# The second batch row's attention, too, in whole fp32 products, with new orders for all engines

**Trace summary.** One profiled execution on the slowest core, in us unless ns is written; L12 is line 12 of the kernel. 1 busy time (PEld: TensorE's weight loads), 2 busy tenths in 40 slices (PEclk: granted clock), 3 DMA queues, 4 the chain that ended last, 5 costly groups with the idle time before them and its releaser, 6 DMA issues.

```text
span 259.1 us, 5044 instructions
## 1 busy us (share of the span) xinstructions
PE 249.9 (96%) x1928; PEld 235.5 (91%) x1928; DVE 161.7 (62%) x342; ACT 113.5 (44%) x233; POOL 134.8 (52%) x158
## 2 busy tenths in 40 slices
PE   7889999999999999999999999999999989999994
PEld 7775767899999999999999999999999989999994
DVE  3446889989766686458684785467356655544223
ACT  2434655472644625563456165160754235413410
POOL 2289992350638625755447176652754337743241
PEclk9677999999999999999999999999999999999999
DMA  5999140002000010010004000010002101010011
GB/s 153 338 397 376 67 164 20 4 0 43 1 3 0 3 42 0 3 41 4 0 10 114 0 3 0 4 22 21 0 1 62 62 3 40 1 43 0 3 40 40
DMA packets 11614, 13.77 MB, mean 53 GB/s; under 512 B 1476, under 2 KB 9924, under 8 KB 11336
## 3 DMA queue, kind: packets, MB, share of 16 engines
q1 hardware_dynamic: 11592, 13.47, 16.2%
HBM read 9.65 MB, written 2.11 MB: 45 GB/s over the span
## 4 chain that ended last, share of the span: by engine, by line
PE 88%; DVE 4%; issue 2%; DMA 2%; ACT 1%; SPq 1%; POOL 1%; DVEq 0%; ACTq 0%
PE pu L369 34%; PE pacc L369 16%; PE pa L369 7%; PE pheads L369 7%; PE pb L369 5%; PE pheads L376 3%; PE pheads L520 2%; PE pheads L481 2%; DMA raw_qkvg<-w_qkvg 2%; PE pb L456 2%; PE pheads L522 2%; PE pheads L509 1%; PE pa L376 1%; PE pacc L408 1%; PE pstate L369 1%
## 5 line engine op out<-in xcount | busy, mean ns | idle before, releaser
L369 PE MATMUL pu<-h_hi,w_hi 128*128 128x256 f32 x256 | 73.3, 286 | 0.0
L369 PE MATMUL pu<-h_hi,w_lo 128*128 128x256 f32 x256 | 72.4, 283 | 0.0
L369 PE MATMUL pu<-h_lo,w_hi 128*128 128x256 f32 x256 | 72.4, 283 | 0.0
L976 POOL TENSOR_TENSOR hid_lo<-hid,hid_hi 128x512 fp32r<-128x512 f32 x31 | 40.0, 1294 | 40.8 <-ACT hid_hi L909 40.7
L369 PEld LDWEIGHTS pu<-h_hi,w_hi 128*128 128x128 f32 x256 | 49.1, 192 | 0.6
L369 PEld LDWEIGHTS pu<-h_lo,w_hi 128*128 128x128 f32 x256 | 49.1, 192 | 0.2
L369 PEld LDWEIGHTS pu<-h_hi,w_lo 128*128 128x128 f32 x256 | 49.0, 192 | 0.0
L904 ACT ACTIVATE silu<-pu 128x512 f32<-128x512 f32 x32 | 18.9, 592 | 41.2 <-PE pu L369 41.0
L757 DVE TENSOR_TENSOR hid<-silu,pu 128x512 f32<-128x512 f32 x32 | 21.8, 683 | 22.2 <-PE pu L369 11.7
L369 PE MATMUL pacc<-w_hi,hid_hi 128*128 128x256 f32 x120 | 35.1, 293 | 0.1
L369 PE MATMUL pacc<-w_hi,hid_lo 128*128 128x256 f32 x120 | 33.9, 283 | 0.0
(11 more groups left out here) (147 smaller groups left out, 590.8 us busy)
## 6 DMA issues: line engine op xcount, KB each, us to landing
raw<-w SPq DMA_DIRECT2D x4, 512.0 KB, 10.3
out<-xres SPq DMA_DIRECT2D x7, 256.0 KB, 2.4
xres<-x SPq DMA_DIRECT2D x1, 1536.0 KB, 14.6
qb<-qkt SPq DMA_DIRECT2D x24, 64.0 KB, 2.1
raw_w<-w SPq DMA_DIRECT2D x1, 1024.0 KB, 8.3
wmod_sb<-wmod SPq DMA_DIRECT2D x1, 1024.0 KB, 10.3
gates<-gate_dram SPq DMA_DIRECT2D x1, 1024.0 KB
xres<-x SPq DMA_DIRECT2D x2, 256.0 KB, 4.5
```

Of the source, the lines that this page charges most:

```text
L369: mm = pe.matmul(ps, a, c, start=start and n == 0, stop=stop and n == len(ops) - 1, skip_group_check=True)
L976: pool.tensor_tensor(hid_lo[:, k % 2], hid32[:, k % 2], hid_hi[:, k % 2].bitcast(F32), ALU.subtract).then_inc(p_hid.sem, 1)
```

**Timings so far.**

| What | Before |
|---|---|
| median of 3 runs | 261.36 us |
| profiled execution, its time / its span | 261.26 us / 259.1 us |
| mean granted TensorE clock | 0.978 |
| TensorE matmul busy | 249.9 us (96%), x1928 |
| VectorE busy | 161.7 us (62%), x342 |
| ScalarE busy | 113.5 us (44%), x233 |
| GpSimd busy | 134.8 us (52%), x158 |
| TensorE share of the chain that ended last | 88% |

**Computes.**

```python
mod = (silu(c) @ wmod).reshape(4, 6, 1, -1)
h = layernorm(x) * (1 + ca) + sa
q, k = rope(h @ Wq.T), rope(h @ Wk.T); v = h @ Wv.T
o = retention(q, k, v)              # causal scores with decay, plus the state carried along N
o = o * rsqrt(mean(o * o) + EPS) * gnorm_w
x = x + ga * ((o * silu(h @ Wg.T)) @ Wo.T)
h = layernorm(x) * (1 + cb) + sb
x = x + gb * (fwht(silu(h @ W1.T) * (h @ W3.T)) @ W2.T)
```

**Patch.** LIGHT goes from 2 to 4, so units 2 and 3 take the branches that units 0 and 1 took: their v, q, k, state and scores are neither rounded to hi nor given a lo, and their products are direct fp32 ones. The order lists of SyncE, TensorE, VectorE, ScalarE and GpSimd are all replaced. The core of the diff, with the first lines of each list:

```diff
--- before.py
+++ after.py
@@ -23,7 +23,7 @@
 E_BUFS = 3
 FLY_OUT = 5
 WARM = 18
-LIGHT = 2
+LIGHT = 4
 PW = HID // PIECES
 GW = 2 * B * D // P
 EPS = 1e-5
@@ -53,56 +53,55 @@
 
 ORDERS = {
     "SP": steps(
-        "0:rows 0:rows.1 0:rows.2 0:rows.3 1:qb 2:qb 3:qb 4:qb 5:qb 0:out 1:out 6:qb 7:qb 2:out 3:out 4:out 5:out "
+        "0:rows 0:rows.1 0:rows.2 0:rows.3 1:qb 2:qb 3:qb 4:qb 5:qb 6:qb 7:qb 0:out 1:out 2:out 3:out 4:out 5:out "
         "6:out 7:out"),
     "PE": steps(
-        "0:cols 0:ht 0:fill.12 0:qk 0:vg 0:qkt 0:vg.1 0:cols.1 1:ht 0:sc 0:rows 0:st 1:qk 0:o 0:o.1 1:vg 1:vg.1 "
-        "0:st.1 0:had 0:yt 1:qkt 2:ht 0:had.1 0:proj 0:had.2 2:vg 2:qk 1:st 0:had.3 0:h2t 2:vg.1 1:sc 2:qkt 0:up "
-        "1:o 1:o.1 3:ht 0:up.1 2:st 1:yt 0:down 3:qk 1:proj 3:vg 0:up.2 0:up.3 1:h2t 3:vg.1 3:qkt 0:down.1 2:sc "
-        "1:up 2:o 2:o.1 0:down.2 2:st.1 0:down.3 1:up.1 2:yt 4:ht 1:up.2 2:proj 1:up.3 4:qk 4:vg 3:st 2:h2t "
...
-        "5:down.1 7:sc 6:up 7:o 7:o.1 6:up.1 5:down.2 5:down.3 7:yt 6:up.2 7:proj 6:down 6:up.3 6:down.1 7:h2t "
-        "6:down.2 6:down.3 7:up 7:up.1 7:up.2 7:down 7:up.3 7:down.1 7:down.2 7:down.3"),
+        "0:cols 0:ht 0:vg 0:qk 0:vg.1 0:cols.1 0:qkt 1:ht 0:st 0:rows 0:sc 1:qk 1:vg 0:o 0:o.1 1:vg.1 0:st.1 "
+        "0:had 2:ht 0:had.1 0:had.2 0:yt 1:qkt 2:vg 0:proj 2:vg.1 2:qk 0:had.3 3:ht 1:st 0:h2t 0:fill.12 1:sc "
+        "0:up 1:o 1:o.1 3:vg 2:qkt 2:st 0:up.1 1:yt 0:up.2 1:proj 3:vg.1 3:qk 0:up.3 1:h2t 2:st.1 0:down 2:sc "
+        "0:down.1 4:ht 0:down.2 2:o 2:o.1 0:down.3 1:up 2:yt 1:up.1 3:qkt 2:proj 3:st 4:vg 4:qk 1:up.2 2:h2t "
...
+        "5:down 5:down.1 7:o 7:o.1 6:up 6:up.1 7:yt 5:down.2 5:down.3 7:proj 6:up.2 6:up.3 7:h2t 6:down 6:down.1 "
+        "7:up 6:down.2 6:down.3 7:up.1 7:up.2 7:down 7:up.3 7:down.1 7:down.2 7:down.3"),
     "DVE": steps(
-        "0:stats 0:norm 0:cols 0:wqk 0:hlo 1:stats 0:rope 0:qb 1:norm 0:sc 0:sc.1 0:cols.1 1:hlo 2:stats 0:st "
-        "3:stats 0:ss 1:rope 0:ss.1 0:rows 2:norm 0:y 0:y.1 0:wo 0:st.1 0:ytlo 4:stats 0:w13 2:hlo 0:proj 0:w2 "
...
+        "0:stats 0:norm 0:cols 1:stats 0:hlo 0:wqk 1:norm 0:rope 0:cols.1 0:qb 1:hlo 2:stats 0:sc 0:sc.1 1:rope "
+        "0:st 3:stats 4:stats 0:ss 0:ss.1 0:rows 2:norm 0:y 0:st.1 0:y.1 2:hlo 0:wo 0:ytlo 0:w2 0:w2.1 3:norm "
...
     "ACT": steps(
-        "0:wqk 0:h 0:wvg 0:vg 0:qkt 0:qb 0:wo 0:kspl 0:vg.1 1:h 0:rows 0:w13 0:w13.1 0:ss 0:w13.2 0:ss.1 1:vg "
-        "1:vg.1 0:yt 2:h 1:kspl 1:qkt 0:w2 0:w2.1 0:w2.2 2:vg 0:h2 2:vg.1 2:kspl 0:up 1:ss 0:hid 0:w2.3 1:ss.1 "
...
+        "0:wvg 0:wqk 0:h 0:vg 0:vg.1 0:kspl 0:qb 1:h 0:qkt 0:rows 1:vg 0:wo 0:w13 0:ss 0:ss.1 0:w13.1 1:vg.1 2:h "
+        "0:yt 0:w2 0:w2.1 1:qkt 2:vg 2:vg.1 0:w2.2 0:w13.2 1:kspl 0:w2.3 0:h2 3:h 1:ss 2:kspl 0:w13.3 1:ss.1 0:up "
...
     "POOL": steps(
-        "0:stats 0:wvg 1:stats 0:rope 0:w2r 0:w2r.1 2:stats 0:w2r.2 0:ss 0:ss.1 1:rope 0:w2r.3 3:stats 0:proj "
-        "2:rope 2:kspl 1:ss 1:ss.1 0:hid 1:proj 3:rope 0:hid.1 4:stats 2:st 0:hid.2 0:hid.3 2:ss 2:ss.1 5:stats "
...
+        "0:stats 0:wvg 1:stats 0:w2r 0:rope 0:w2r.1 2:stats 0:w2r.2 0:w2r.3 0:ss 0:ss.1 1:rope 3:stats 0:proj "
+        "2:rope 1:ss 4:stats 1:ss.1 0:hid 0:hid.1 1:proj 0:hid.2 3:rope 0:hid.3 2:ss 2:ss.1 1:hid 1:hid.1 2:proj "
...
```

**Predicted.** TensorE was taken to set the end, with time won or lost in its own work and its idle or slow stretches. 0.5 + 1.3 + 1.0 - 1.0 = +1.8 us on 261.36 gave 263.2 us, range 260.2 to 265.6.

**After the run.** The edit cost 0.63% of the run time.

| | Before | After |
|---|---|---|
| median of 6 runs | 261.01 us (260.10 to 261.88) | 262.70 us (261.91 to 263.07) |
| profiled execution, its time / its span | 261.26 / 259.1 us | 262.77 / 260.7 us |
| TensorE matmuls | 249.9 us busy, x1928 | 249.3 us, x1914 |
| VectorE, ScalarE, GpSimd busy | 161.7, 113.5, 134.8 us | 156.9, 108.5, 128.9 us |

The ratio of after to before is 1.0063, 95% interval 1.0037 to 1.0089: slower by about 1.65 us. The other three engines lost some 16 us of work together, and the kernel did not get faster.

A forecast was written before the change was run, and what follows sets the result against it.

The forecast's parts named there:

- the filler: Twelve dummy products, now between unit 0's second transposition and first up-projection, where TensorE had real work: about 1.3 us more.
- the products: Direct fp32 products in units 2 and 3: scores add 0.3 us, state and output products 0.2 us, together 0.5 us.
- the start: v and gate ahead of q and k: h begins some 2 us later, no filler bridges the gap; 1 us on the end.
- the tail: The new order of the kernel's tail may give 1 us back.
- TensorE sets the end: TensorE fills 45 to 60 us at full clock; work spared on the other three engines should buy almost nothing by itself.
- the rest: State and output products look nearly alike in both forms; 0.2 us more allowed for them.
- a wait that exists anyway: Rival: filler falls into an existing wait, new orders close the start's gaps and keep the clock up; 259.8 us, faster 0.22.
- another GpSimd step: At the start, GpSimd does a Hadamard step of W2 ahead of unit 0's rope; counted within the start's 1 us.

**Why the prediction came out right, and which of its terms did not.**

The kernel became slower by 0.63% (262.70 against 261.01 us, 1.65 us by the ratio), and the prediction said 263.2 us, slower. That its sum came close is luck in part: of its four terms the filler was 1.3 us too high, the products 0.46 us and the start 0.94 us too low, and these errors cancel (the fourth, the tail, was off by 0.3 us).

The main cause is in two parts: the direct products, about 1.0 us, which the timed runs show, and the new orders, about 0.6 us net, which only the traces show. Direct fp32 products cost TensorE more time than products of halves: with LIGHT changed alone, under the old orders, the kernel took 262.05 us against 261.06 us (ratio 1.0041, interval 1.0016 to 1.0065), and the loss in its trace, 0.96 us, lay wholly behind the first up-projection. The new orders delay the chain through unit 0's attention, so that unit 0's first up-projection starts at 49.60 instead of 47.66 us under the same products: 1.94 us. Behind it they give back 1.28 us (207.57 us to the last product instead of 208.85 us), 1.1 us of it in two waits for VectorE that are gone. 0.96 + 1.94 - 1.28 is 1.62 us; the two traces of before and after differ by 1.55 us. Each of these figures is read from one execution, and the intervals of the two ratios, 1.0063 with everything changed and 1.0041 with LIGHT alone, overlap, so the part of the orders is not clear of noise in the timed runs.

- *TensorE sets the end, so the work spared on the other engines buys nothing by itself.* Right. With LIGHT alone changed, 30 steps of VectorE, ScalarE and GpSimd were gone and the kernel was not faster.
- *Direct products cost 0.5 us more (0.3 for scores, 0.2 allowed for the rest).* Right in direction, half the size: 0.96 us. Scores were 0.32 us. The term that was mis-sized is the rest, which was allowed for as "nearly alike": unit 3's output step took 2.60 instead of 2.41 us; all output products cost 0.26 us more and the state products 0.4 us.
- *The filler, twelve dummy products moved from the start into a full stretch, costs 1.3 us there.* Wrong. With the filler taken out of the changed kernel it took 262.43 us (ratio 1.0064, against 1.0063 with it), 1.37 us of idle time stood in its place, and the up-projection began at 49.62 us. It fills the wait for unit 0's second normalized input. The prediction counted the length of the filler in place of asking when the next step's operand is ready; it did name the right mechanism, a wait that exists anyway, but only as the way to a faster kernel. What the filler was worth is its old place: put back behind the first transposition, it brought the up-projection 0.95 us sooner in one trace (0.2 us of it from weights that landed sooner), which the timed runs do not show clear of noise (262.27 us).
- *The start, with v and gate first, costs 1 us at the end.* Right in mechanism, too small: the first normalized input h began 2.8 us later, TensorE stood idle for 6.4 us, and the granted clock was 0.50 from 10 to 18 us. The whole head costs 1.94 us. With the start alone as before, the up-projection came 1.36 us sooner in the trace (262.00 us median, ratio 1.0047). The other 0.58 us is not pinned down. The chain then runs through GpSimd, which now does both last Hadamard steps of W2 before the root of unit 0's output norm; with the start as before and the later of these two steps moved back as well, the transposed output came 1.0 us sooner (35.62 instead of 36.63 us), but the up-projection did not. The prediction named another GpSimd step, the one ahead of the rope.
- *The new tail gives 1 us back.* The size was near (1.28 us behind the first up-projection), the place was not the end: from the last part of the last up-projection to the last product it is 7.41 us before and 7.40 us after. What came was 1.1 us from two waits of 0.91 and 0.18 us at 208 and 234 us, where VectorE's normalization had been late for TensorE.

What stays open: how the 1.94 us of the head divide in device time. The start is worth 1.36 us in one traced execution and 0.4 us by the ratios of the timed runs, with intervals that overlap. Putting one GpSimd Hadamard step and its TensorE product alone later did not gain but lost 2.5 us (265.17 us); with the start as before as well it took 263.63 us, 1.6 us more than with the start alone as before (262.00 us). In both, two VectorE steps stand ahead of the low half that unit 0's output projection needs and take 1.8 us each beside GpSimd, and the moved product, 0.86 us, no longer fills a wait. The order lists hang together, and no run here names a single step of them as the cause.

**What to carry to other kernels.**

A filler, or any instruction in a full row of work, is priced by the next operand's time of arrival: remove it on paper and see what the following step would wait for. Replace split products by direct ones only after adding every product form by the distance between starts, since forms that look alike can differ by a fifth (one direct 128x256 product 0.43 us, its three products of halves 0.36 us). When a list of steps is changed, compare the kernels at the first point behind which the limiting engine is never idle, and follow the chain back from there.

**What the runs showed of the hardware.**

VectorE operations with two SBUF inputs of 128x512 took 1.77 to 1.80 us where GpSimd ran additions beside them, and 0.93 and 0.74 us where it did less or nothing (h_lo and wo_lo). y_lo, which has one input in PSUM, took 0.69 us in the middle of two such additions, before:

```profile
37.01 0.69 DVE L591 TENSOR_TENSOR y_lo<-pheads,y_hi 128x512 fp32r<-128x512 f32 x1 [0.74 <-ACT y_hi L886]
```

The Trainium skill, "SBUF — State Buffer", section "SBUF: two separate sides", says that a VectorE operation with two SBUF inputs and a GpSimd operation that reads SBUF take a shared port pair in turn, each for a whole instruction. The trace agrees: h_lo takes 0.68 us alone, and beside two GpSimd additions, 2.96 us together, it takes 1.78 us, longer by most of one such addition (1.27 us).

The granted clock of a stretch has to be held against the lengths of the products in it. With LIGHT alone changed, the rows read (stretch as in the tables above, then timeline):

```profile
10.00:14.00 4.00, 3.97 (x22) 3.70 (x21) 1.76 (x6) 2.60 (x4) 1.01 (x1) 1.00 0.99 382
9.89 2.91 PE L359 MATMUL pu<-zeros 128*128 128x256 f32 x12
```

The granted clock is 1.00, yet the twelve dummy products took 2.91 us, where twelve such took 1.67 us at 46.85 us in the changed kernel. The same holds where only the GpSimd step stands later: 1.00 from 14 to 18 us, with six v and gate products in 2.90 us, as in the changed kernel at 0.50. So the start of these executions had a slow stretch whether the record shows it or not. It lay at different places, and the first up-projection began at 47.73 us before and at 47.66 us with LIGHT alone changed all the same.

A fall of the clock did reach the chain once: with only the GpSimd step later, after waits of 0.61 and 1.03 us, the granted clock was 0.57 from 40 to 42 us, and 18 matmuls took 4.7 instead of 2.9 us. Such waits do not always bring it: with the start as before as well, waits of 0.62, 1.02 and 0.74 us were followed by 1.00 and by products of full length.
